# Context repetition, first values, one Tanh and Gelu's table load moved; constant products added on TensorE at the start

### What is the reference?

```python
x = x + tanh(g_xattn[0]) * L0_xattn(layernorm(x), ctx)   # softmax(q k^T * SCALE) v, @ W_proj + b_proj
x = x + tanh(g_ffn[0])   * L0_ffn(layernorm(x))          # top 2 of 8: gelu(x w1 + b1) w2 + b2
x = x + tanh(g_xattn[1]) * L1_xattn(layernorm(x), ctx)
x = x + tanh(g_ffn[1])   * L1_ffn(layernorm(x))          # top 2 of 8: silu(x wg) * (x wu) wd, plus a shared expert
```

### What was edited?

ScalarE's Tanh of the gates and its scaling of the projection's bias move from before the first context copy into the loop over the pairs, after the second queries are kept. The first values move one step up in TensorE's list, from behind pair 1's turn to behind pair 0's. The dummy Gelu, ahead of which the table is loaded, moves from the start of the experts to behind the last exponents of layer 0's attention. TensorE multiplies the identity by itself, 8 times before its wait for the context and 4 times before its wait for the attention's weights; nothing reads these products.

```diff
+WARM = 8
@@ act_attention, loop over the pairs
                 if p:
                     keep_q(p - 1)
+                if L == 0 and p == 2:
+                    act.wait_ge(U["gates_loaded"], 48)
+                    nc.scalar.activation(TG[:], TG[:], ACT.Tanh).then_inc(U["bproj_ready"], 1)
+                    act.wait_ge(U["bproj_ready"], 1)
+                    nc.scalar.activation(bproj[:], bproj[:], ACT.Copy, scale=TG[:, 0:1]
+                                         ).then_inc(U["bproj_ready"], 1)
                 if L == 0 and p == 3:
                     repeat_context(1)
@@ act_attention, loop over the tiles
                 if i >= 7 and i % 4 == 3:
                     keep_logits(i // 4 - 1)
+                if L == 0 and i == NT - 1:
+                    nc.scalar.activation(mark[:, 2:3], onec[:], ACT.Gelu)
@@ act_experts0
             keep_turned(NT + 2)
-            nc.scalar.activation(mark[:, 2:3], onec[:], ACT.Gelu)
             keep_xt(0, 0)
@@ block.scalar
-            act.wait_ge(U["gates_loaded"], 48)
-            nc.scalar.activation(TG[:], TG[:], ACT.Tanh).then_inc(U["bproj_ready"], 1)
-            act.wait_ge(U["bproj_ready"], 1)
-            nc.scalar.activation(bproj[:], bproj[:], ACT.Copy, scale=TG[:, 0:1]).then_inc(U["bproj_ready"], 1)
             act_experts0(act, *act_attention(act, 0))
@@ pe_attention, loop over the pairs
                     turn(p)
-                if L == 0 and p == 1:
+                if L == 0 and p == 0:
                     values(0)
@@ block.tensor
+            pe.wait_ge(U["consts_set"], 1)
+            for _ in range(WARM):
+                nc.tensor.matmul(PS[:, 3, 0:P], ident[:], ident[:], start=True, stop=True)
             pe.wait_ge(U["ctx_loaded"], 16)
-            pe.wait_ge(U["consts_set"], 1)
@@
             last.then_inc(U["ctx_t"], 1)
+            for _ in range(WARM // 2):
+                nc.tensor.matmul(PS[:, 3, 0:P], ident[:], ident[:], start=True, stop=True)
             pe.wait_ge(U["ctx_copied"], 1)
             pe.wait_ge(U["attn_w_loaded"], 16)
```

### What did one profiled run look like?

How to read it: one execution, slowest core, us unless ns; L and a number is a source line. 1 busy time by engine, 2 the same in 40 slices (tenths; PEclk the granted TensorE clock), 3 DMA queues, 4 the chain that set the end, 5 groups by cost and what they waited for, 6 DMA issues and landing times.

```text
span 825.7 us, 16186 instructions
## 1 busy us (share of the span) xinstructions
PE 789.1 (96%) x5509; PEld 680.7 (82%) x5510; DVE 358.6 (43%) x937; ACT 333.0 (40%) x885; POOL 394.2 (48%) x482
## 2 busy tenths in 40 slices
PE   5999997899999999999997989999999999999997
PEld 5889986799999999999996878998676777777775
DVE  4487888363111111111113788876583222222227
ACT  2456664453333333333332345666442322333331
POOL 5601213776777777777742201111105666667610
PEclk9999999799999999999998999999999999999999
DMA  7901105566777777777745920100101122222228
GB/s 226 348 11 49 50 21 198 142 191 175 210 209 210 208 209 206 200 188 193 203 92 161 363 66 27 40 27 21 46 13 40 59 65 64 64 64 64 72 79 277
DMA packets 60134, 106.35 MB, mean 129 GB/s; under 512 B 9293, under 2 KB 49824, under 8 KB 55080
## 3 DMA queue, kind: packets, MB, share of 16 engines
q0 software_dynamic: 21312, 66.55, 29.8%
q1 hardware_dynamic: 38039, 38.79, 14.5%
q10 hardware_dynamic: 720, 0.17, 0.1%
HBM read 86.82 MB, written 18.67 MB: 128 GB/s over the span
## 4 chain that ended last, share of the span: by engine, by line
PE 85%; DVE 6%; DMA 5%; issue 2%; ACT 1%; SPq 0%; POOL 0%; DVEq 0%; POOLq 0%; ACTq 0%
PE PS L1883 17%; PE PS L1892 16%; PE PS L1967 14%; PE PS L1986 7%; PE PS L1714 7%; PE PS L1696 4%; PE PS L1737 4%; PE PS L1617 3%; PE PS L1668 3%; PE PS L1977 2%; PE PS L1593 1%; DMA arena<-parts 1%; PE PS L1958 1%; DMA X<-in_x_dram 1%; PE PS L1872 1%
## 5 line engine op out<-in xcount | busy, mean ns | idle before, releaser
L823 ACT ACTIVATE arena<-PS,arena 128x128 f32<-128x128 f32 x312 | 88.9, 368 | 176.1 <-PE PS L1883 176.1
L1883 PEld LDWEIGHTS PS<-arena,W 128*128 128x128 f32 x1248 | 146.8, 193 | 4.5 <-ACT arena L811 2.4
L1967 PE MATMUL PS<-W 128*128 (+1 forms) x440 | 148.6, 460 | 0.9 <-ACT W L851 0.9
L1883 PE MATMUL PS<-arena,W 128*128 128x128 f32 x1248 | 147.5, 277 | 1.9 <-ACT arena L811 1.7
L1892 PE MATMUL PS<-W,arena 128*128 x624 | 141.2, 379 | 0.7 <-DVE arena L1459 0.7
L1892 PEld LDWEIGHTS PS<-W,arena 128*128 128x128 f32 x624 | 115.9, 191 | 15.2 <-issue 1.1
L434 POOL TENSOR_SCALAR small<-small 128x1 f32<-128x1 f32 (+1 forms) x48 | 10.5, 219 | 207.2 <-DVE small L1080 174.5
L1459 DVE TENSOR_TENSOR arena<-PS,AW 128x256 f32<-128x256 f32 x39 | 16.6, 425 | 210.1 <-PE PS L1892 194.6
L1967 PEld LDWEIGHTS PS<-W 128*128 128x128 f32 x440 | 78.7, 190 | 28.2 <-ACT W L851 1.4
L457 POOL DMA_INDIRECT share<-shares,row_of x78 | 73.8, 946 | 25.6 <-issue 23.1
L1986 PE MATMUL PS<-W 128*128 (+1 forms) x330 | 80.7, 380 | 0.7 <-ACT W L860 0.6
(11 more groups left out here) (297 smaller groups left out, 1123.5 us busy)
## 6 DMA issues: line engine op xcount, KB each, us to landing
W<-in_L_ffn_w_dram SPq DMA_DIRECT2D x8, 1024.0 KB, 11.7
rows<-XN SPq DMA_DIRECT2D x32, 128.0 KB, 1.7
arena<-parts SPq DMA_DIRECT2D x16, 256.0 KB, 3.9
W<-in_L_ffn_w_gate_dram SPq DMA_DIRECT2D x8, 352.0 KB, 7.1
W<-in_L_ffn_w_up_dram SPq DMA_DIRECT2D x8, 352.0 KB, 7.5
X<-in_x_dram SPq DMA_DIRECT2D x4, 512.0 KB, 9.9
sums<-X SPq DMA_DIRECT2D x4, 512.0 KB, 3.0
X<-sums SPq DMA_DIRECT2D x4, 512.0 KB, 6.0
```

The costliest lines, as they stand in the source:

```text
L823: last = nc.scalar.activation(FB["HT"][:, u, 4 * s + c], PS[:, 2 * u + s, c * P:(c + 1) * P], ACT.Gelu, bias=BC[:, u, 4 * s + c:4 * s + c ...
L1883: last = nc.tensor.matmul(PS[:, 2 * u + s, c * P:(c + 1) * P], W1S[q][:, k, (4 * s + c) * P:(4 * s + c + 1) * P], FB["XT"][:, u, k], start ...
L1967: last = nc.tensor.matmul(PS[:, 2 * u + s, 0:F1], FS["XT"][:, u, k], W1a[:, bass.ds(ex * WG1 + (s * KC + k) * F1, F1)], start=k == 0, stop ...
```

### How fast was the old version?

| | us |
|---|---|
| median of 3 runs | 829.33 |
| lowest, highest | 826.23, 830.07 |
| the profiled execution's own time | 827.61 |
| its span in the trace | 825.7 |
| TensorE busy with products | 789.1 (96%) |
| VectorE, ScalarE, GpSimd busy | 358.6, 333.0, 394.2 |
| TensorE's share of the chain that ended last | 85% |

### Faster or slower?

Run time stayed within half a per cent, down by 0.44%.

| | before | after |
|---|---|---|
| median of 20 executions, us | 828.63 | 824.65 |
| lowest, highest | 826.23, 830.07 | 822.20, 827.76 |
| the profiled execution's own time | 827.61 | 825.53 |
| its span in the trace | 825.7 | 823.5 |

The ratio is 0.9956 with a 95% interval of 0.9947 to 0.9964: the kernel is 0.44% faster, 4.0 us by the medians.

A forecast was written before the change was run, and what follows sets the result against it. The prediction took TensorE to bound the kernel, with both places of the change on the chain that ends last. 3.5 us at the start plus 1.3 at the experts, 4.8 off 829.3, gave 824.5 us, range 821.5 to 828.0.

The forecast's parts named there:

- The larger chance, 0.57: For the whole kernel: faster by over 0.5%; 0.39 stood on within 0.5%, 0.04 on slower by over 0.5%.
- The start was to give 3.5 us: Layer 0's start: values end near 16.5 us instead of 21.67, pair 3 is normalised from 21.0 instead of 24.54; 3.5 us.
- TensorE's full pace: First values at the start: added products bring TensorE's later pace, 4.71 us for 40 products, so values end near 16.5 us.
- the old pace: First values at the start: 40 products take 7.09 us; values then end near 19.1 us and the gain is 2.6 us.
- fit into waits for transfers: TensorE at the start: the constant products fit into waits for transfers; the strongest way to no gain had them delay 1 us.
- fit into ScalarE's idle time: ScalarE in the loop over pairs: Tanh and the bias's scaling (0.75 us) fit into about 1.1 us idle per pair.
- The table load was to give 1.3 us: Start of the experts: the 1.28 us load right before the copy for the first expert product goes, giving 1.3 us.
- its new place was to cost nothing: End of layer 0's attention: the load delays the last tile's copies about 0.65 us, hidden by VectorE's routing until 140.5 us.
- The sum of 4.8 us: Whole kernel: 3.5 us at the start plus 1.3 us at the experts, reaching the end as a shift.

### Why was the prediction right, and where a step was not?

The forecast was 824.5 us in a range of 821.5 to 828.0, the measured median is 824.65 us, against 828.63 before. **The main cause is that the first values end at 15.65 us instead of 21.67, before VectorE comes to mask them at 17.94. TensorE goes on to the pairs' turns and queries sooner, and VectorE's list no longer waits 3.59 us for the values; that list is now what holds TensorE up (pair 3's turn waits 1.06 us for it and starts at 21.53 us instead of 25.40), so that 3.8 of the 6.0 us reach the first scores product, which starts at 35.24 us instead of 39.05.** The two moves bring this by themselves (35.24 us too with the constant products left out), and the constant products by themselves bring most of it (35.83 us in the kernel before with them). Gelu's table load gives about another microsecond where the experts begin.

That the forecast and the median are 0.15 us apart is partly luck. The forecast took 4.8 us off a median of 829.33 us from three executions; the median of 20 is 828.63, and the measured gain 4.0. The two differences, 0.7 and 0.8 us, cancel. The larger chance, 0.57, stood on faster by over 0.5%; the measured 0.44% lies below that.

- **The start was to give 3.5 us, by VectorE's list.** Right in mechanism and nearly in size: pair 3 was to be normalised from 21.0 us and is from 20.76; 3.8 us at the first scores product. Values that end still sooner bring nothing, since VectorE reaches them only at 17.94 us: without the constant products they end at 16.73 us, and the first scores product starts at the same time.
- **The constant products were to bring TensorE's full pace, without which 2.6 us were expected.** This step failed. With the constant products left out and the rest of the change kept, the first scores product starts at 35.24 us just the same, and the time is 824.98 us. TensorE goes from the keys (8.83 us) over pair 0's turn to the values (11.87 us) without a wait there, and the 40 records of the values take 4.86 us. Without constant products, each kernel with a wait ahead of the values runs them slower: with only the values moved it is 0.71 us, and they take 6.86; with only Tanh moved it is 1.15 us ahead of pair 1's turn, and they take 6.50; before the change it was 1.69 us, and they took 7.09. So the 7.09 us, reckoned with as the old pace, are no steady pace: the records are 213 ns apart up to 19.7 us and 112 ns from there on, and what the moves change is when that comes (12.4 us with both moves and no constant products, 17.3 with the values alone moved, 18.2 with Tanh alone). The constant products alone, added to the kernel before, do bring the full pace for the values (4.61 us from 13.83) and a lead of 3.2 us at the first scores product. When they bring it differs: at 7.1 and 8.6 us in two traces of the changed kernel, at 12.3 us in the kernel before with them. So the two parts of the change buy the same thing twice. The Trainium skill, "TensorE: Matmul & The Clock Gate", section "What's actually happening", says that "the default state is throttled, and activity releases the throttle"; this trace agrees, with 16 records of the constant products in 3.57 us (223 ns each) at first and 40 records of the same size in 4.61 us (115 ns each) after them.
- **The constant products were to fit into waits for transfers.** Wrong: 8 products are 16 records in the trace, and they take 3.57 us, so that the context is turned at 7.25 us instead of 5.88. The faster keys (1.22 us instead of 2.39) make up for that in the changed kernel's first trace: they end at 10.42 us, and at 11.22 without the constant products.
- **Tanh and the bias's scaling were to fit into ScalarE's idle time.** Right: they run from 21.00 to 21.74 us, and ScalarE's next copy, at 22.22, still waits 0.49 us for TensorE.
- **The table load was to give 1.3 us, its new place was to cost nothing, as VectorE's routing work would hide a delay of 0.65 us.** The mechanism was right, the gain a third smaller. With the load put back alone, the last tile's copies start at 130.91 us against 131.51 with it moved, but the next product that waits for VectorE's routing starts at 136.84 us in both, and the first block's turn at 143.60 against 143.65, so the new place costs nothing; the first expert product then starts 0.86 us later (145.66 against 144.80), since the load overlaps 0.4 us of the turn, and layer 1's keys 1.2 us later. The time (825.35 against 824.88 us) cannot show a difference of that size. The Trainium skill, "ScalarE: Activation LUTs", section "What ACT_TABLE_LOAD costs", gives about 1283 ns for the load and about 1380 ns of drain beside it. The load is 1.28 us here too, but no drain is seen: in the second trace of the changed kernel the activation ahead of it ends at 130.10 us, the load starts at 130.11, and the next copy starts at 131.51; the measurement decides.
- **The sum of 4.8 us was to reach the end.** Partly: a second trace of the changed kernel leads by 4.7 us at layer 1's keys (438.97 against 443.69 us), the first one by 2.8. The shift is not safe, though: in the kernels with one part of the start alone, a lead of 3.2 us at the first scores product (constant products) ended as 1.0 us by the medians, and one of 1.5 us (values moved) as nothing that can be measured. Of the two traces of the changed kernel the first has TensorE's granted clock low from 127 to 137 us (means of 0.83 and 0.66 in the two stretches of 10 us there), which no other trace of the study has; its lead fell from 3.8 to 1.4 us by 139 us. The second lost its lead between 475 and 494 us, at a clock of 0.50 from 480 to 490 us. The 20 executions show how much such stretches weigh: 11 with a mean clock of 0.987 or more have a median span of 821.8 us, the 9 with 0.985 or less 824.1 us. The kernel before scatters as well (spans of 823.9 to 830.8 us in 35 executions, clocks of 0.978 to 0.988). By these means the scatter does not account for the 4.0 us measured instead of 4.8, or for the 3.0 of a second set of 12 executions (824.88 against 827.86): the clock of the changed kernel's executions, on average 0.986 in the 20 and 0.984 in the 12, is about that of the 35 of before, 0.985. What takes the rest stays open.

### What carries over to other kernels?

When the consumer's list caps what a producer can give (here VectorE comes to the values at 17.9 us), two remedies for the same wait do not add: leave each out in turn before keeping both. Here moving work into the gap of the bound engine did what filler work does, since the engine then ran on without a wait; each half of the move was worth nothing alone (ratios of 1.0001 and 1.0006). What a change of half a per cent does is better read at a mark just behind it (35.24 and 35.12 us in two traces) than from medians whose executions scatter by several microseconds; whether it reaches the end is read from the medians alone.

### What did the runs show of the hardware that was not expected?

- A float32 product of 128 x 128 by 128 columns stands as two records in the trace, a float32 transpose as one: 8 constant products are 16 records, the 20 products of the first values are 40, the 4 transposes of a pair's turn are 4. Whoever prices a product from a transpose's row is off by a factor of two.
- The granted clock reads 1.00 for the first stretches of every trace, while the products there run at half their later pace (223 ns against 115 ns a record). The traces' own record of the clock begins only with its first change, at 19.8 us in the kernel before and at 7.1 us in the changed one, and there the records go from 213 ns apart to 112. Ahead of that point the 1.00 says nothing, and the records' own spacing tells the pace.
- Later on the granted clock does show it: stretches at 0.50, that is 1.2 GHz, follow waits of TensorE (in the second trace of the changed kernel it is busy for 6.65 us from 470 to 480 us, and the clock is 0.50 from 480 to 490), and lie elsewhere from one execution of the same kernel to the next. Between two traces of the changed kernel this moved the lead at the first expert product by 2.1 us.
